# Text rows of an attention stage normalised by another engine, buffer fills issued in another stage, first row loads two steps' numbers earlier

## The diff under test

ScalarE writes the normalised text rows, as x * r + (-mean * r) by an activation with scale and bias, at the start of step s for tile s + 1; VectorE, which keeps the Newton iterations of all inverse roots, adds one operation that forms -mean * r. ScalarE's routing exponential moves from behind the exponentials of the step to its start, and its tanh moves behind the copy of the transposed text. The fills of `xs2` move to sets 8 to 15 of the first expert stage, ahead of each set's loads on SyncE's queue. The first two row loads move from steps 16 and 18 to 15 and 17. GpSimd's scatters of the second batch spread over steps 14 to 17, two tiles each, where steps 14 and 15 had three. `fill` stays allocated past the attention stage.

```diff
@@ -129,6 +129,7 @@
         eidf = sb("eidf", [P, G2])
         eid = sb("eid", [P, G2], I32)
         cell_v = sb("cell_v", [P, 2])
+        fill = sb("fill", [P, 2, RW])
         cell_a = sb("cell_a", [P, 1])
 
 
@@ -166,7 +167,6 @@
             from_spare = sa("from_spare", [P, 2, NT])
             seg1 = sa("seg1", [P, 2 * E * HT])
             m1c = sa("m1c", [P, B // 2, E])
-            fill = sa("fill", [P, 2, RW])
             nullc = sa("nullc", [P, 2])
             gcol = sa("gcol", [P, KC])
             gscale = sa("gscale", [P, KC])
@@ -220,6 +220,7 @@
              "score_ps", "score_ready", "max_ready", "sub_ready", "exp_ready", "rec_ready", "prob_ready",
              "probT_ps", "probT_ready"))
         dve_self = sem("dve_self")
+        text_stats = sem("text_stats")
 
         rt_sub, rt_exp, rt_hot, rt_pos, rt_taken, rt_done = (sem(n) for n in (
             "rt_sub", "rt_exp", "rt_hot", "rt_pos", "rt_taken", "rt_done"))
@@ -418,10 +419,8 @@
                     w1_load(0, 0, "W1a")
                 if s == 10:
                     w2_load(0, 0, "W2a")
-                if 10 < s < NP_ + 3:
-                    empty_slots(1, xs2, G2, s - 11)
-                if s in (NP_, NP_ + 2):
-                    k = (s - NP_) // 2
+                if s in (NP_ - 1, NP_ + 1):
+                    k = (s - NP_ + 1) // 2
                     sp.wait_ge(rows_out[k], 16 * 2 * TPB)
                     sp.wait_ge(text_kept[k], 16 * NP_ // 2)
                     sp.wait_ge(textT_ps, NP_)
@@ -440,8 +439,8 @@
                     sp.wait_ge(o_out[p % 2], 48 * (p // 2))
                 sp.dma_start(xh[p % 2][:], rows(io["x"], p)).then_inc(o_in[p % 2], 16)
 
-            sp.wait_ge(filled[1], 16 * 2 * -(-G2 // FILL))
             for n in range(E, 2 * E):
+                empty_slots(1, xs2, G2, n - E)
                 last = n == 2 * E - 1
                 moe1_loads(n, 1, 0 if last else n + 1 - E, ("sW1", "sW2") if last else ("W1a", "W2a"))
                 if n == E + 1:
@@ -912,6 +911,17 @@
                     act.wait_ge(gate_ps, i)
                 A_(aT[:].rearrange("p u k n -> p (u k n)"), bank[6][:], ACT.Copy).then_inc(aT_ready, 1)
 
+            def normed(i):
+
+                if i in (0, 4):
+                    act.wait_ge(text_stats, 1 + i // 4)
+                if i >= 2:
+                    act.wait_ge(textT_ps, i - 1)
+                    act.wait_ge(text_kept[i % 2], 16 * (i // 2))
+                for t in (2 * i, 2 * i + 1):
+                    last = A_(text[i % 2][:, t % 2, :], X[:, t, :], ACT.Identity, bias=ln[:, 0, t:t + 1], scale=ln[:, 1, t:t + 1])
+                last.then_inc(text_ready, 1)
+
             def tanh(i):
                 act.wait_ge(rstd_ready, i + 1)
                 for u in range(2):
@@ -938,6 +948,11 @@
                         last = A_(head, head, ACT.Exp, bias=smax[par][u][:, h:h + 1], accum_out=ssum[u][:, h:h + 1])
                     last.then_inc(exp_ready, 1)
 
+                if s in (8, 12):
+                    r = (s - 8) // 4
+                    route_exp(r + 1, RA[:, ROUTED[r][0], :])
+                if s < NP_ - 1:
+                    normed(s + 1)
                 if Bs:
                     prob_t(0)
                 if s >= 4:
@@ -949,15 +964,12 @@
                     prob_t(1)
                 if A:
                     exps(0)
-                if s in (8, 12):
-                    r = (s - 8) // 4
-                    route_exp(r + 1, RA[:, ROUTED[r][0], :])
-                if s >= 3:
-                    tanh(s - 3)
                 if s < NP_ - 1:
                     act.wait_ge(textT_ps, s + 2)
                     A_(tT[:].rearrange("p u k n -> p (u k n)"), bank[0][:], ACT.Copy).then_inc(textT_ready, 1)
                 folds(s, 1)
+                if s >= 3:
+                    tanh(s - 3)
                 if A:
                     exps(1)
                 if 12 <= s < 16:
@@ -1140,6 +1152,7 @@
             def text_rsqrt(at):
                 link(ve.tensor_scalar(t_b[:, at], t_a[:, at], EPS, None, ALU.add))
                 rsqrt(r1[:, at], t_b[:, at], t_c[:, at])
+                ve.scalar_tensor_tensor(mean[:, at], mean[:, at], -1.0, r1[:, at], ALU.mult, ALU.mult).then_inc(text_stats, 1)
 
             def score_scale(at):
                 link(ve.tensor_scalar(t_a[:, at], t_a[:, at], 1.0 + EPS, EPS * EPS, ALU.mult, ALU.add))
@@ -1332,7 +1345,7 @@
 
             def att_step(s):
                 par = s % 2
-                A, L, M, C = 0 <= s < NP_, s < NP_ - 1, 1 <= s < NP_ + 1, 3 <= s
+                A, M, C = 0 <= s < NP_, 1 <= s < NP_ + 1, 3 <= s
 
                 def mask_and_max(u):
                     v.wait_ge(score_ps, 2 * s + u + 1)
@@ -1370,13 +1383,6 @@
                     place((s - 9) // 4, bank[0])
                 if M:
                     sums(1)
-                if L:
-                    if s >= 1:
-                        v.wait_ge(textT_ps, s)
-                        v.wait_ge(text_kept[1 - par], 16 * ((s - 1) // 2 + 1))
-                    for u in range(2):
-                        last = normed(2 * s + 2 + u, text[1 - par][:, u, :], row(X, 2 * s + 2 + u))
-                    last.then_inc(text_ready, 1)
                 if s in (8, 12):
                     choose_two((s - 8) // 4)
                 if s in (9, 13):
@@ -1397,7 +1403,6 @@
                 if s >= 14:
                     w_rest(0, s - 14, 0)
 
-            att_step(-1)
             score_scale(first_batch)
             v.wait_ge(mask_in, 16)
             link(ve.tensor_scalar(maskb[:, :, 1:NK], mask8[:].rearrange("p (b n) -> p b n", b=B), FMAX, -FMAX, ALU.mult,
@@ -1749,7 +1754,7 @@
                         po.indirect_dma_start(dram, bass.IndirectOffsetOnAxis(ap=slot[k][:, j:j + 1], axis=0),
                                               AR[:, j, :], None).then_inc(done, 16)
 
-            SCATTERS = {10: (1, 1), 11: (1, 1), 12: (1, 1), 13: (1, 1), 14: (1, 2), 15: (1, 2), 16: (1, 1)}
+            SCATTERS = {10: (1, 1), 11: (1, 1), 12: (1, 1), 13: (1, 1), 14: (1, 1), 15: (1, 1), 16: (1, 1), 17: (1, 1)}
 
             def scatter(s, part):
 
@@ -1764,6 +1769,7 @@
                 first = TPB * r + sum(sum(SCATTERS[t]) for t in range(10 + 4 * r, s)) + part * SCATTERS[s][0]
                 scatter_rows(xs1, first, SCATTERS[s][part], rows_out[r])
 
+            pool.wait_ge(consts, NCONST)
             for s in range(NP_ + 3):
                 att_step(s)
 
```

## The program it belongs to

```python
def _L0_xattn_ref(text, img, mask, probs, ln_gamma, null_kv, Wq, Wkv, Wo, out_gamma, w_gate, w1, w2):
    attended = _cross_attn(text, img, mask, ln_gamma, null_kv, Wq, Wkv, Wo, out_gamma)
    activated = jnp.tanh(attended) + text
    moe_out = _moe(activated, probs, w_gate, w1, w2)      # relu experts, gates g1, g2
    return jnp.tanh(moe_out + activated)

def _L0_ffn_ref(x, gate_w, W1, b1, W2, b2, sW1, sb1, sW2, sb2):
    ...
    h = jax.nn.gelu(jnp.einsum('th,ehf->tef', x_flat, W1) + b1[None], approximate=False)
    y = jnp.einsum('tef,efh->teh', h, W2) + b2[None]
    out = jnp.einsum('teh,te->th', y, combine)            # top 2 of 8 experts
    sh = jax.nn.gelu(x_flat @ sW1 + sb1, approximate=False)
    out = out + sh @ sW2 + sb2
    return out.reshape(B, S, H)

x = x + _L0_xattn_ref(_layernorm(x, axis=-1), ctx_1024, mask_BxS2_bk0, fside_BxS_0, ...)
x = x + _L0_ffn_ref(_layernorm(x, axis=-1), ...)
```

## Where the time went without the edit

| | value |
|---|---|
| median time | 1386.97 us |
| the profiled execution | 1386.62 us, span 1385.0 us |
| granted TensorE clock, mean | 0.973 |
| TensorE busy | 1310.1 us (95%) |
| VectorE busy | 952.8 us (69%) |
| ScalarE busy | 838.2 us (61%) |
| GpSimd busy | 557.2 us (40%) |

### One profiled run, no edit

The page is one execution under the profiler, slowest core; times in us unless marked ns, Lnnn a source line. Parts: engine busy times, 40 slices in busy tenths (PEclk is TensorE's granted clock), DMA queues, the critical chain, the costliest instruction groups (busy, mean ns, idle before and its releaser), DMA issues.

```text
span 1385.0 us, 29260 instructions
## 1 busy us (share of the span) xinstructions
PE 1310.1 (95%) x10060; PEld 1265.2 (91%) x10060; DVE 952.8 (69%) x1966; ACT 838.2 (61%) x1860; POOL 557.2 (40%) x470
## 2 busy tenths in 40 slices
PE   7999887699999999999988999799999999999997
PEld 5787776599999999999988999799999999999996
DVE  4788989466555567777685643268887777777884
ACT  5676666234444444443444565478888888888884
POOL 2222447315763325445433067413333333333334
PEclk9999999889999999999978999899999999999999
DMA  9143457556665566656553245457777777777774
GB/s 310 58 148 104 131 182 229 186 171 168 184 178 145 138 206 159 167 166 179 146 199 115 69 157 185 162 194 234 224 227 223 228 236 240 238 237 229 234 221 90
DMA packets 140672, 252.66 MB, mean 182 GB/s; under 512 B 19024, under 2 KB 118592, under 8 KB 126272
## 3 DMA queue, kind: packets, MB, share of 16 engines
q1 hardware_dynamic: 107552, 202.11, 43.0%
q0 software_dynamic: 32608, 49.70, 17.3%
q10 hardware_dynamic: 448, 0.04, 0.1%
HBM read 165.70 MB, written 73.52 MB: 173 GB/s over the span
## 4 chain that ended last, share of the span: by engine, by line
PE 76%; DVE 8%; POOL 7%; issue 3%; ACT 3%; DMA 3%; SPq 0%; POOLq 0%; ACTq 0%; DVEq 0%
PE bank L717 64%; POOL xs L1749 5%; PE bank L621 3%; PE bank L676 3%; PE bank L657 2%; ACT area L938 1%; PE bank L758 1%; DMA text<-xs 1%; PE bank L611 1%; DVE area L1344 1%; PE bank L567 1%; PE bank L665 1%; DVE smax L1350 1%; PE bank L640 0%; DMA AR<-acc 0%
## 5 line engine op out<-in xcount | busy, mean ns | idle before, releaser
L717 PE MATMUL bank<-x_h,w_h 128*128 128x256 f32 x1392 | 404.6, 291 | 1.2 <-DVE h_l L1544 0.6
L717 PE MATMUL bank<-x_l,w_h 128*128 128x256 f32 x1392 | 396.7, 285 | 0.0
L717 PE MATMUL bank<-x_h,w_l 128*128 128x256 f32 x1392 | 396.6, 285 | 0.0
L717 PE MATMUL bank<-w_h,h_h 128*128 128x256 f32 x1392 | 394.6, 283 | 0.0
L717 PE MATMUL bank<-w_h,h_l 128*128 128x256 f32 x1392 | 394.0, 283 | 0.0
L717 PE MATMUL bank<-w_l,h_h 128*128 128x256 f32 x1392 | 393.9, 283 | 0.0
L1299 DVE TENSOR_TENSOR w_l<-raw,w_h 128x1024 fp32r<-128x1024 f32 x224 | 268.4, 1252 | 16.7 <-ACT w_h L901 16.7
L717 PEld LDWEIGHTS bank<-x_h,w_h 128*128 128x128 f32 x1392 | 270.1, 194 | 1.8 <-DVE x_l L1304 1.0
L717 PEld LDWEIGHTS bank<-x_l,w_h 128*128 128x128 f32 x1392 | 270.1, 194 | 0.0
L717 PEld LDWEIGHTS bank<-x_h,w_l 128*128 128x128 f32 x1392 | 269.8, 194 | 0.0
L717 PEld LDWEIGHTS bank<-w_l,h_h 128*128 128x128 f32 x1392 | 267.1, 192 | 0.0
(11 more groups left out here) (229 smaller groups left out, 1754.8 us busy)
## 6 DMA issues: line engine op xcount, KB each, us to landing
raw<-in_W1b SPq DMA_DIRECT2D x39, 1024.0 KB
raw<-in_W2b SPq DMA_DIRECT2D x39, 1024.0 KB, 5.1
text<-xs SPq DMA_DIRECT2D x71, 256.0 KB, 4.9
xs<-fill SPq DMA_DIRECT2D x26, 680.0 KB, 5.8
raw<-in_W1a SPq DMA_DIRECT2D x16, 1024.0 KB
raw<-in_W2a SPq DMA_DIRECT2D x16, 1024.0 KB, 5.0
b2b<-in_b SPq DMA_DIRECT2D x39, 128.0 KB, 4.5
X<-in_x SPq DMA_DIRECT2D x4, 1024.0 KB, 12.7
```

The lines of the kernel that those rows point to most:

```text
L717: last = mm(dst, lhs(c, p), rhs(c, q), start=(c == 0 and n == 0), stop=(c == chunks - 1 and n == 2))
```

## On the chip

New time over old: 0.9947, so faster.

The changed kernel takes 1380.91 us (median of 4 runs, 1378.92 to 1382.44) beside 1388.09 us for the kernel before in the same session. The ratio is 0.9947, with a 95% interval of 0.9928 to 0.9966: faster by about 7 us, where 17.5 were forecast. The profiled execution took 1382.44 us, its span is 1380.9 us, the mean granted clock 0.973 as before.

What follows compares the result with a forecast made beforehand. The prediction took TensorE to bound plain attention steps and the expert stage. Routing steps 9, scatters 2.5, first row load 4 and second 2 summed to 17.5 us saved: 1369 us, 1360 to 1380 in 8 cases of 10.

Steps and rivals of the forecast that it cites:

- Plain steps: Plain attention steps: TensorE busy 11.40 of 11.40 us, so moving two normalisations to ScalarE (8.75 us busy) changes nothing.
- Routing steps: 9 us: Attention steps with routing: about 6 us from the earlier exponential, about 4.5 from the normalisation; 9 of 10.5 us counted.
- Hand-over: 8.5 us: Attention to experts: fewer scatters in step 15 give 2.5 us, the first row load 4, the second 2.
- All ahead of an expert stage that TensorE bounds, so it should reach the end.: Expert stage: the whole 17.5 us gained ahead of it should reach the kernel's end, giving 1369 us.
- a rival that was named: Expert stage: fills ahead of eight sets' loads cost some 3 us each, 24 lost, 1394 us; slower by over 0.2%: 0.07.

## Afterwards

### Why the prediction was wrong

The direction was right and the size was not: 17.5 us forecast, 7 measured. The main cause of the measured outcome: moving the normalisation of the text rows to ScalarE cost 9.4 us, where the forecast had it save 4.5 in the routing steps and cost nothing elsewhere. With the normalisation put back on VectorE and all else left, the kernel took 1372.6 us, 0.9879 of before instead of 0.9947. The rest of the change thus gained 16.8 us. That this is near the 17.5 of the forecast is chance: it gained more than forecast at the hand-over to the experts, and lost over 5 us in the expert stage where the forecast had no loss.

- **Plain steps: "worth nothing there, and ScalarE has room".** This step failed. The forecast put the price of two more operations on ScalarE in every plain step at nothing, because it counted busy time (8.75 us of an 11.40 us step, so there seemed to be room). The plain step grew to 12.20 us, because ScalarE and TensorE form a closed round in each step: ScalarE copies probabilities, TensorE multiplies and transposes, ScalarE copies again, then come 16 exponentials and a tanh, and the normalisation was put at the end of that. The round was 12.20 us with the 0.98 us of the new work, so by estimate 11.2 without it, just under TensorE's 11.40. ScalarE stood idle 2.58 us in each step, yet inside the round, waiting for TensorE's transposes. With the same two operations placed in that wait the step was 11.40 us again and the kernel took 1375.3 us, 6.0 less than the change.
- **The operation itself** had the length to be expected. The trace has 593 ns for one 128x256 normalisation on ScalarE. The Trainium skill, "ScalarE: Activation LUTs", section "What ACT_TABLE_LOAD costs", gives 280 ns + 0.833 ns per column with a pointer bias and 93 ns for a second pointer, an estimate of 586 ns at 256 columns; the trace agrees.
- **The start** was not in the forecast. ScalarE's first normalisation stands behind its key and value copies, so the text transposes started 1.2 us later. In the changed kernel's trace TensorE was then granted 0.50 of its clock from 24 to 28 us where it had 1.00, the first scores took 4.53 us instead of 2.37, and step 0 was 3.29 us late. Five more traces with ScalarE normalising had 0.60 to 1.00 there and were 1.99 to 3.39 us late. Up to step 5 the delay grew to 5.05 us even with the normalisation in ScalarE's wait, because ScalarE, copying keys and values, has no such wait in the first steps. With VectorE normalising, step 0 was 0.11 us late, at full clock, and step 5 was 0.01.
- **Routing steps: 9 us.** The mechanism was right, and so was the size where the normalisation did not stand in the round: with it in ScalarE's wait the kernel gained 9.4 us from step 5 to step 15. With VectorE normalising it gained 4.1 there, 5.5 of them in steps 8 and 12 from the routing exponential at the start of the step (6 forecast) and some lost again in steps 11 and 14. So taking the normalisation off VectorE's chain was worth 5.4 us (4.5 forecast): 1.2 in each of steps 9, 13 and 14, nothing in step 10, the rest in steps 8, 11 and 12. In the change as it is, the longer round took 2.4 us from step 5 to 8, and step 10 took 2.1 us more, where the normalisation lay on the chain and the granted clock fell to 0.57 from 162 to 166 us. So from step 5 to step 15 it gained only 2.4 us, and step 15 is 3.82 us later than before.
- **Hand-over: 8.5 us** (2.5 for the spread scatters, 4 for the first row load, 2 for the second). From attention step 15 to the fourth row tile of the expert stage it brought 12.2, and 15.8 with VectorE normalising. Taking back one part at a time and reading the fourth row tile, the early loads were worth 2.9 us, the fills' leaving 3.8, the spread scatters 1.7; the other 3.8 of the 12.2 fall to no single part. That the fills of the second buffer leave SyncE's queue in the attention stage was put at nothing in the sum, and it is the largest of the three. The first load was issued 9.2 us earlier (12 forecast), and TensorE no longer waited for it. The second load was put at 2 us because it now waits for the scatters of step 17. That wait exists, but the tile was turned 11.7 us earlier (267.40 instead of 279.08): it was issued 9 us earlier and landed 2.8 us after its issue (5.41 before), with no fill ahead of it. What the forecast left out is that the wait then moves on: the third tile's load, behind the last residual's stores and 2 MB of weights, is on the chain with 8.70 us.
- **"All ahead of an expert stage that TensorE bounds, so it should reach the end."** This failed too, by a rival that was named but stands at nothing in the sum: the fills, now ahead of the loads of eight sets of the expert stage, might cost 3 us in each. Only one of the eight lost (set 10), and 5.4 us at once, because there the 1.36 MB of fills come on top of 3.3 MB of weights, sums and x ahead of one row tile, which landed 9.86 us after its issue. Without a fill in this set the kernel took 1377.3 us, 5.0 less than the change, and TensorE was busy 29.96 of 30 us there. The Trainium skill, "DMA: Bandwidth & Descriptors", section "Queues, rings and completion order", says that a DMA engine takes the descriptors of one issuing queue in ring order. The 9.86 us landing behind the fills agrees.

The sum at the fourth row tile shows how much hung on the place of one operation: with the normalisation in ScalarE's wait that tile came 20.2 us earlier than before the change, with VectorE normalising 19.8, and in the change as made 8.4. The first two lost 6.6 and 5.3 us of it again in set 10, the change as made 5.4. Whether these gains add to that without the fill of set 10 was not tried in one kernel.

### What to carry to other kernels

Room on an engine is not its idle time but its slack in the round it works in: follow the chain once round a step, and put new work where that engine waits for the round's other member, not behind the work that the other waits for. Look also at the first steps, where the engine may have other work and no such wait. Fills and other transfers without a deadline belong in the sets whose queue has little else: look for the one set that already carries extra loads ahead of a tile that TensorE needs. When a load comes off the chain, look at which load is next in the queue before counting the whole wait as gained.

### What the runs showed of the hardware

A delay of 1.2 us on TensorE's input at the start became 3.3 us in the changed kernel's trace: its wait ahead of the text transposes grew from 0.99 to 2.16 us, and the granted clock, 1.00 in the kernel before, fell to 0.50 from 24 to 28 us. Five other traces with the same wait of 2.16 us had 0.60, 0.65, 0.69, 0.74 and 1.00 there, so the same wait was not always followed by the same clock; the one with 1.00 had 0.57 from 56 to 60 us instead. A 256 KB row tile landed 2.8 us after its issue with the stores ahead of it issued 4 us earlier, 5.41 to 6.91 us with two fills and two stores right ahead, and 9.86 us behind 4.7 MB issued in 7.6 us: with one size, what was ahead in the queue set the landing.
